# Casts of quantised x on ScalarE, a down stage that begins with half steps, and a last output sent by tile

### What is the reference?

```python
def _act_fake_quant(x, clip_factor):
    scale = jax.nn.sigmoid(clip_factor) * jnp.max(jnp.abs(x)) / QMAX
    return jnp.clip(_ste_round(x / scale), -QMAX - 1.0, QMAX) * scale
...
xq = _act_fake_quant(x, clip_x[0])
gate = jnp.einsum('bsh,ih->bsi', xq, _weight_fake_quant(w_gate))
up = jnp.einsum('bsh,ih->bsi', xq, _weight_fake_quant(w_up))
h = _act_fake_quant(jax.nn.silu(gate) * up, clip_down[0])
return jnp.einsum('bsi,hi->bsh', h, _weight_fake_quant(w_down))
...
x = x + jnp.tanh(g_ffn[0]) * _L0_ffn_ref(_layernorm(x, axis=-1), ...)
```

### What does the change do?

The casts of x for chunks 1 to 15 move from VectorE to ScalarE, behind silu of units 3 and 5. Step 0 of the down stage has its int8 and its bf16 made in two halves of 128 tokens. The scale chain runs ahead of ones and sdiag on VectorE, and TensorE's product of the two comes behind step 0. The last step's two output tiles are sent by two DMAs of 256 KB.

```diff
@@ -467,7 +468,7 @@
                         load_h(n + RING)
                     n += 1
             for n in range(4):
-                sp.wait_ge(y_out[n], 16 * STEPS // 4)
+                sp.wait_ge(y_out[n], 16 * STEPS // 4 + (16 if n == (STEPS - 1) % 4 else 0))
 
 
         @block.gpsimd
@@ -588,9 +589,15 @@
             for n in range(2):
                 pool.wait_ge(x2_in[n], 16 * CH // 2)
             for q, (c, half) in enumerate(STEPS_AT):
-                pool.wait_ge(y_scaled, 2 * q + 2)
-                nc.gpsimd.dma_start(x_out[c][:, 2 * half:2 * half + 2, :], y_of(q),
-                                    accum_op=ALU.add).then_inc(y_out[q % 4], 16)
+                if q < STEPS - 1:
+                    pool.wait_ge(y_scaled, 2 * q + 2)
+                    nc.gpsimd.dma_start(x_out[c][:, 2 * half:2 * half + 2, :], y_of(q),
+                                        accum_op=ALU.add).then_inc(y_out[q % 4], 16)
+                else:
+                    for s in range(2):
+                        pool.wait_ge(y_scaled, 2 * q + s + 1)
+                        nc.gpsimd.dma_start(x_out[c][:, 2 * half + s, :], y_of(q)[:, s, :],
+                                            accum_op=ALU.add).then_inc(y_out[q % 4], 16)
 
 
         @block.tensor
@@ -904,24 +911,29 @@
                 chunk(c, c % 2)
 
 
-            pe.wait_ge(b2_step, 5)
-            pe.wait_ge(const_made, 3)
-            pe.wait_ge(h_made, IB * CH)
-            nc.tensor.matmul(score[:, 3, :], ones[:], sdiag[:], start=True, stop=True).then_inc(sd_mm, 1)
-
+            def output_scales():
+                pe.wait_ge(b2_step, 9)
+                pe.wait_ge(const_made, 3)
+                nc.tensor.matmul(score[:, 3, :], ones[:], sdiag[:], start=True, stop=True).then_inc(sd_mm, 1)
 
             def down(q, half):
-                pe.wait_ge(hq_made, q + 1)
+                if q:
+                    pe.wait_ge(hq_made, q + 1)
                 for s in range(2):
+                    if q == 0:
+                        pe.wait_ge((hq_first, hq_made)[s], 1)
                     wait(pe, y_scaled, 2 * q + s - 3)
                     for it in range(IB):
                         last = nc.tensor.matmul(work[:, 2 * half + s, :], hq[:, half, it, s * P:(s + 1) * P],
                                                 Wd_T[:, it, :], start=(it == 0), stop=(it == IB - 1))
                     last.then_inc(d_mm, 1)
 
+            pe.wait_ge(h_made, IB * CH)
             pe.wait_ge(w_in, 16 * (IB + DB))
             for q in range(STEPS):
                 down(q, q % 2)
+                if q == 0:
+                    output_scales()
 
 
         @block.scalar
@@ -1219,9 +1231,20 @@
 
             pair = [[work[:, 0, :]], [work[:, 2, :]], [score[:, 0, :]]]
 
+            def cast_x(c, half):
+                act.wait_ge(xq_step, 4 * c + 2 * half + 2)
+                if c == 1:
+                    act.wait_ge(xqt_mm, 2)
+                else:
+                    act.wait_ge(xqt_in, 64 * (c - 1))
+                two = slice(2 * half, 2 * half + 2)
+                nc_a.activation(xq[:, two], xq_i8[:, two], ACT.Copy).then_inc(xq_made, 1)
+
             def chunk(c, down=None):
                 for it in range(IB):
                     silu(c, it)
+                    if c < CH - 1 and it in (3, 5):
+                        cast_x(c + 1, it // 2 - 1)
                     if down is not None and it == 4:
                         weight_units(IB + down, 1, sd[:, down:down + 1])
                     if down is not None and it == 6:
@@ -1237,7 +1260,7 @@
                 chunk(c, c - 1 if 0 < c <= DB else None)
 
 
-            act.wait_ge(b2_step, 8)
+            act.wait_ge(b2_step, 4)
             act.wait_ge(h_made, IB * CH)
             n = 0
             for q, (c, half) in enumerate(STEPS_AT):
@@ -1248,7 +1271,13 @@
                 else:
                     h = hs[:, c % KEPT, half]
                 wait(act, hq_made, q - 1)
-                nc_a.activation(hi8[:, q % 2], h, ACT.Copy, scale=scl[:, 3:4]).then_inc(hi8_made, 1)
+                if q == 0:
+                    for s in range(2):
+                        part_of = slice(s * P, (s + 1) * P)
+                        nc_a.activation(hi8[:, 0, :, part_of], h[:, :, part_of], ACT.Copy,
+                                        scale=scl[:, 3:4]).then_inc((hi8_first, hi8_made)[s], 1)
+                else:
+                    nc_a.activation(hi8[:, q % 2], h, ACT.Copy, scale=scl[:, 3:4]).then_inc(hi8_made, 1)
 
 
         @block.vector
@@ -1619,12 +1648,8 @@
                 v.tensor_scalar(xq_i8[:, j, :], x2[:, c % 2, j, :], stat2[:, 0, t], rstd2[:, t],
                                 ALU.subtract, ALU.mult).then_inc(xq_step, 1)
 
-            def cast_x(c, half):
-                dve.wait_ge(xq_step, 4 * c + 2 * half + 2)
-                if c == 1:
-                    dve.wait_ge(xqt_mm, 2)
-                elif c > 1:
-                    dve.wait_ge(xqt_in, 64 * (c - 1))
+            def first_cast(half):
+                dve.wait_ge(xq_step, 2 * half + 2)
                 two = slice(2 * half, 2 * half + 2)
                 v.tensor_copy(xq[:, two], xq_i8[:, two]).then_inc(xq_made, 1)
 
@@ -1660,13 +1685,11 @@
                         weight_rates(IB + down, 1)
                     if more and it < 4:
                         quantise_tile(c + 1, it)
-                    elif more and it < 6:
-                        cast_x(c + 1, it - 4)
 
             for half in range(2):
                 for j in (2 * half, 2 * half + 1):
                     quantise_tile(0, j)
-                cast_x(0, half)
+                first_cast(half)
             dve.wait_ge(xqt_mm, 2)
             v.tensor_copy(xqT[:, 0, :, 2 * P:], score[:, 3, :].bitcast(bf16).rearrange("p (a k) -> p a k", a=DB)
                           ).then_inc(xqt_first, 1)
@@ -1676,23 +1699,30 @@
 
             dve.wait_ge(h_max, PAIRS * CH)
             v.tensor_reduce(gm[:, 1:2], hmax[:].rearrange("p c n -> p (c n)"), AX.X, ALU.max).then_inc(b2_step, 1)
+            dve.wait_ge(b2_red, 1)
+            v.tensor_scalar(scl[:, 2:3], gmr[:, 1:2], gates[:, 3:4], None, ALU.mult).then_inc(b2_step, 1)
+            dve.wait_ge(b2_step, 2)
+            v.tensor_scalar(scl[:, 4:5], scl[:, 2:3], 1.0 / QMAX, None, ALU.mult).then_inc(b2_step, 1)
+            dve.wait_ge(b2_step, 3)
+            v.reciprocal(scl[:, 3:4], scl[:, 4:5]).then_inc(b2_step, 1)
+            v.tensor_scalar(scl[:, 5:6], scl[:, 4:5], gates[:, 1:2], None, ALU.mult).then_inc(b2_step, 1)
             dve.wait_ge(gu_mm, IB * CH)
             v.memset(ones[:], 1.0).then_inc(const_made, 1)
             for d in range(DB):
                 v.tensor_scalar(sdiag[:, d * P:(d + 1) * P], ident[:], sd[:, d:d + 1], None,
                                 ALU.mult).then_inc(b2_step, 1)
-            dve.wait_ge(b2_red, 1)
-            v.tensor_scalar(scl[:, 2:3], gmr[:, 1:2], gates[:, 3:4], None, ALU.mult).then_inc(b2_step, 1)
-            dve.wait_ge(b2_step, 6)
-            v.tensor_scalar(scl[:, 4:5], scl[:, 2:3], 1.0 / QMAX, None, ALU.mult).then_inc(b2_step, 1)
-            dve.wait_ge(b2_step, 7)
-            v.reciprocal(scl[:, 3:4], scl[:, 4:5]).then_inc(b2_step, 1)
-            v.tensor_scalar(scl[:, 5:6], scl[:, 4:5], gates[:, 1:2], None, ALU.mult).then_inc(b2_step, 1)
-            dve.wait_ge(b2_step, 9)
-            dve.wait_ge(sd_mm, 1)
-            v.tensor_scalar(sdrow[:], score[:, 3, :], scl[:, 5:6], None, ALU.mult).then_inc(sdrow_made, 1)
-            dve.wait_ge(sdrow_made, 1)
-
+
+            def first_halves():
+                for s in range(2):
+                    part_of = slice(s * P, (s + 1) * P)
+                    dve.wait_ge((hi8_first, hi8_made)[s], 1)
+                    v.tensor_copy(hq[:, 0, :, part_of], hi8[:, 0, :, part_of]).then_inc((hq_first, hq_made)[s], 1)
+
+            def output_row():
+                dve.wait_ge(b2_step, 5)
+                dve.wait_ge(sd_mm, 1)
+                v.tensor_scalar(sdrow[:], score[:, 3, :], scl[:, 5:6], None, ALU.mult).then_inc(sdrow_made, 1)
+                dve.wait_ge(sdrow_made, 1)
 
             def cast(q, half):
                 dve.wait_ge(hi8_made, q + 1)
@@ -1708,10 +1738,12 @@
                     v.tensor_tensor(y_of(q)[:, s, :], work[:, 2 * (q % 2) + s, :], sdrow[:],
                                     ALU.mult).then_inc(y_scaled, 1)
 
-            cast(0, 0)
+            first_halves()
             for q in range(STEPS):
                 if q + 1 < STEPS:
                     cast(q + 1, (q + 1) % 2)
+                if q == 0:
+                    output_row()
                 scale(q)
 
 
```

More of the change, by code:

```diff
@@ L252, in build @@
         h_in = [sem(f"h_in{n}") for n in range(RING)]
+        hi8_first, hq_first = map(sem, ("hi8_first", "hq_first"))
         hi8_made, hq_made, d_mm, y_scaled = map(sem, ("hi8_made", "hq_made", "d_mm", "y_scaled"))
```

### Where does the old version spend its time?

One profiled execution on the slowest core, in us unless ns is written; L12 is line 12 of the kernel. 1 busy time (PEld: TensorE's weight loads), 2 busy tenths in 40 slices (PEclk: granted clock), 3 DMA queues, 4 the chain that ended last, 5 costly groups with the idle time before them and its releaser, 6 DMA issues. The chain is left out here.

```text
span 1183.4 us, 17590 instructions
## 1 busy us (share of the span) xinstructions
PE 1100.7 (93%) x6473; PEld 547.1 (46%) x6473; DVE 911.7 (77%) x1348; ACT 722.8 (61%) x1154; POOL 535.3 (45%) x413
## 2 busy tenths in 40 slices
PE   4998999999999999999999769999999999799997
PEld 4554555545554455545554334434444444344443
DVE  4796788778877888877878469989999998656663
ACT  4667778787878878787775334454333333555551
POOL 2066897778877797778876500000000000022231
PEclk9999999999999999999999879999999999899999
DMA  8125655775557655675444536877766220799997
GB/s 272 56 45 140 151 114 144 183 176 115 129 154 185 152 119 150 154 178 125 95 93 111 118 138 207 304 243 245 223 249 223 71 71 18 278 293 312 312 244 107
DMA packets 248624, 198.17 MB, mean 167 GB/s; under 512 B 225624, under 2 KB 226137, under 8 KB 237146
## 3 DMA queue, kind: packets, MB, share of 16 engines
q1 hardware_dynamic: 242298, 180.26, 53.5%
q0 software_dynamic: 4608, 16.78, 7.8%
q10 hardware_dynamic: 1632, 0.01, 0.1%
HBM read 78.63 MB, written 64.25 MB: 121 GB/s over the span
## 5 line engine op out<-in xcount | busy, mean ns | idle before, releaser
L885 PE MATMUL work<-xqT,W_T 128*128 128x512 bf16 x1024 | 235.9, 382 | 5.9 <-DVE hs L1645 5.1
L1218 ACT ACTIVATE sil<-work,wsc 128x512 f32<-128x512 f32 x128 | 87.9, 687 | 123.8 <-PE work L885 122.6
L885 PEld LDWEIGHTS work<-xqT,W_T 128*128 128x128 bf16 x1024 | 97.4, 98 | 137.0 <-DVE hs L1645 14.0
L524 POOL TENSOR_TENSOR Pl<-Pr,Ph 128x1232 f16<-128x1232 f32 x64 | 155.1, 2435 | 5.3 <-ACT Ph L988 5.3
L918 PE MATMUL work<-Wd_T,hq 128*128 128x512 bf16 x704 | 154.2, 382 | 2.9 <-DVE hq L1700 2.9
L585 POOL PARTITION_ALL_REDUCE gmr<-gm x1 | 0.4, 354 | 326.5 <-DVE gm L1678 326.5
L517 POOL TENSOR_TENSOR Pr<-Pr,r 128x1232 f32<-128x1232 f32 x64 | 144.0, 2251 | 5.0
L1358 DVE TENSOR_REDUCE mx<-score 128x8 f32<-128x616 f32 x128 | 101.2, 791 | 30.9 <-PE score L735 30.8
L1645 DVE SCALAR_TENSOR_TENSOR hs<-work,wsc,sil 128x512 f32<-128x512 f32 x128 | 95.5, 747 | 33.3 <-ACT sil L1218 33.3
L510 POOL TENSOR_TENSOR fd<-Pr 128x624 f32<-128x624 f32 x45 | 68.3, 1517 | 98.2 <-ACT Pr L980 98.2
L1650 DVE TENSOR_REDUCE hmax<-hs 128x1 f32<-128x1024 f32 x96 | 108.6, 1131 | 3.3
(11 more groups left out here) (207 smaller groups left out, 2188.2 us busy)
## 6 DMA issues: line engine op xcount, KB each, us to landing
h_dram<-hs SPq DMA_DIRECT2D x20, 1408.0 KB, 7.8
hl<-h_dram SPq DMA_DIRECT2D x15, 1408.0 KB, 12.2
xs<-in_x SPq DMA_DIRECT2D x16, 1024.0 KB, 4.9
out_x<-xs SPq DMA_DIRECT2D x16, 1024.0 KB, 5.8
x<-out_x SPq DMA_DIRECT2D x16, 1024.0 KB, 10.9
out_x<-y POOLq DMA_DIRECT2D x16, 512.0 KB, 11.7
out_x<-y_more POOLq DMA_DIRECT2D x16, 512.0 KB, 11.6
hl_more<-h_dram SPq DMA_DIRECT2D x5, 1408.0 KB, 11.4
```

Source lines behind the costliest of these rows:

```text
L524: nc.gpsimd.tensor_tensor(by_head(Pl[:, n, :H * KEYS], KEYS), by_head(Pr[:, j, :]), by_head(Ph[:, n, :H * KEYS], KEYS), ALU.subtract).then ...
L885: last = nc.tensor.matmul(psum, W_T[:, k, kb, it * P:(it + 1) * P], xqT[:, half, kb, :], start=(kb == 0), stop=(kb == DB - 1))
L1218: nc_a.activation(sil[:, it % 2, :], gate, ACT.Silu, scale=wsc[:, 0, it:it + 1]).then_inc(sil_made, 1)
```

### How long did it take before?

| what | value |
| --- | --- |
| time, median of 3 | 1184.06 us |
| profiled execution | 1185.24 us, its span 1183.4 us |
| TensorE / VectorE / ScalarE / GpSimd busy | 93% / 77% / 61% / 45% |
| granted TensorE clock, whole span | 0.979 |
| TensorE idle before L885, work banks | 5.9 us, of it 5.1 us for VectorE's hs |
| TensorE busy, 858 to 1011 us (153 us) | 153.00 us at a granted clock of 1.00 |
| TensorE busy, 1020 to 1170 us (150 us) | 149.20 us at a granted clock of 0.98 |
| a chunk with a block of w_down, same unit to same unit (754.66 to 775.62) | 20.96 us |
| a later chunk, likewise (975.60 to 994.79) | 19.19 us |

### What happened to the run time?

Run time stayed within half a per cent, down by 0.41%.

The changed kernel takes 1179.93 us, the median of 16 runs (1175.80 to 1186.88), beside 1184.71 us for the kernel before in 16 runs (1181.25 to 1191.76). The ratio is 0.9959, 95% interval 0.9942 to 0.9975: between 3.0 and 6.9 us faster. Timed a second time, beside the kernel before once more, it came to 0.9965 (0.9951 to 0.9979). The profiled execution took 1180.1 us, its span 1178.3 instead of 1183.4 us.

The account below looks back on a forecast made before the run. It took TensorE's waits on VectorE's hs to bound gate and up, the path scale chain, hi, hq, TensorE the seam, and the last store the end. Savings 2.0 + 1.2 + 1.0 = 4.2 us gave 1179.9 us, between 1177.3 and 1183.2.

Parts of the forecast that it names:

- 2.0 us in the gate and up stage: Gate and up stage: without VectorE's casts, 0.5 us saved in each of four chunks that also quantise w_down.
- 1.2 us at the seam between the stages: Seam: TensorE starts the down stage some 2.2 us sooner, against 1.0 us for the moved product; net 1.2 us.
- 1.0 us at the end: Last store: first tile sent sooner leaves half the bytes behind the last product; 1.0 us saved, issue not shrinking.
- the right chain: Four w_down chunks: ScalarE waits 1.84 us for VectorE's reciprocal; TensorE waits for hs; reciprocal some 0.5 us sooner without casts.
- the cast behind the reciprocal: Four w_down chunks: after the reciprocal VectorE spends 0.68 us on a cast ahead of the next hs.
- step 0 was to start 2.2 us sooner: Seam: halved hi and hq, and sdiag out of the scale chain's way, start TensorE's down stage some 2.2 us sooner.
- was to cost 1.0 us: Seam: product of ones and sdiag, moved behind step 0 into TensorE's busy stretch, estimated at 1.0 us at full clock.
- the first matmuls run at half the clock either way: Start of down stage: first matmuls at half clock either way, then TensorE continuous, so the net 1.2 us reaches the end.
- The slower outcome, 1185.5 us: Whole kernel: casts hold up silu where ScalarE casts w_down, product costs its full 2 us; ends at 1185.5 us.

### Why was the prediction right, and where it missed?

The prediction said 1179.9 us, as the sum of 2.0 us in the gate and up stage, 1.2 us at the seam between the stages, and 1.0 us at the end. The kernel took 1179.93 us, from 1184.71 us. The sum held, one of its three terms did not. That forecast and median agree so closely is partly luck: the errors of the terms, +0.4, -0.5 and +0.1 us by the profiles, cancel, the forecast started from a median of 1184.06 us instead of 1184.71, and the gain itself is known only as 3.0 to 6.9 us.

**The main cause of the gain is the first of the two casts, in the four chunks that also quantise w_down.** Each of them takes 20.35 us instead of 20.95 us, 0.60 us less, 2.4 us in all, about half of the 4.8 us measured. Ten other chunks keep their 19.19 us to the hundredth, though VectorE is relieved of two casts of 0.68 to 0.69 us in each: they were not what TensorE waited for there. With both casts moved and nothing else changed, the four chunks took 20.35 to 20.36 us.

**Why it is that cast.** In these chunks ScalarE waits for VectorE's reciprocal before it can quantise w_down, and silu of the next units stands behind that work; VectorE's hs, which needs silu, then comes late, and TensorE waits for the bank. The first cast stands ahead of the reciprocal on VectorE, the second behind it. With only the first moved, the reciprocal and silu of unit 7 behind it came 0.60 us sooner and the four chunks took 20.36 us; with only the second moved both stayed where they were and the chunks took 20.96. The prediction named the right chain and said 0.5 us per chunk, worked out from the cast's 0.68 us; the chunks gained 0.60. It also listed the cast behind the reciprocal as a cost, and that step was wrong: it was worth nothing.

**The seam between the stages was mis-sized, 0.7 us instead of 1.2, and most of the 0.7 is not its own.** Its parts: step 0 was to start 2.2 us sooner, and it started 2.14 us sooner. The product of ones and sdiag, moved from idle time into TensorE's busy stretch, was to cost 1.0 us, and it cost 0.86 us. The step that failed was that the first matmuls run at half the clock either way, taken to mean equally long. The clock rose 4.2 us after step 0's first matmul in the kernel before, and 5.4 us after it in the changed kernel (5.2 us in a second trace). Half of the difference is lost time, 0.6 us.

The full loss is larger, as the casts changed the seam too. With the casts alone moved, and with the first alone, step 0 starts where it did before, but the clock rises 3.3 and 3.2 us after its first matmul, and the way from silu of the last unit to the last output tile is 162.26 and 162.25 us instead of 162.74. So 0.5 of the 0.7 us came with the casts. Against these two, the new seam, at 162.03 and 161.93 us, gained 0.2 to 0.3 us. Counted from silu of the last unit, the rise comes at 11.8 and 11.7 us with the old seam and at 11.8 and 11.6 us with the new one. Step 0 began 2.14 us sooner and the rise stayed in place, so half of the 2.14 us was lost at half clock, and 0.86 us went to the product. Why the rise stayed there is open.

**What was given back could be had.** With the rest of the change kept and the product alone put back ahead of step 0, step 0 starts 0.37 us later, since the product isn't quite done. But the product no longer stands between the matmuls of the down stage, the clock rises 1.2 and 1.4 us after step 0's first matmul, and the way from silu of the last unit to the last output tile is 159.51 and 159.60 us, 2.4 us less than in the changed kernel. The kernel then took 1178.25 us beside 1179.93; the traces, two of each kernel, show the difference clearly; the times only lean that way, as their intervals overlap. Making step 0's inputs in halves, with the scale chain ahead of sdiag, was the right half of that part of the change. Putting the product behind step 0 was the wrong half.

**The tail held.** The last issue takes 0.86 us whatever its size, as the prediction said; from there to the end the kernel takes 7.4 to 7.6 us in four profiles with one store of 512 KB and 6.3 to 6.5 us in four with two of 256 KB. That is 1.1 us, where 1.0 was taken. No run changed the store alone, but behind the last output tile nothing else differs.

**The slower outcome, 1185.5 us, did not come.** It needed the casts to hold up silu where ScalarE also casts w_down, and the product of ones and sdiag to cost its full 2 us. The product cost 0.86 us. The cast behind silu 3 fits the gap of 1.04 us between two silu: silu 4 starts 7.02 us into the fourth chunk in both kernels. The cast behind silu 5 does hold up silu 6, which starts 11.32 instead of 10.79 us into it. But hs of unit 6 comes behind the reciprocal on VectorE anyway, and it starts 12.58 instead of 13.78 us into the chunk.

The Trainium skill, TensorE: Matmul & The Clock Gate, Part 1, says that the throttled state is the default, that activity releases it, and that the point of release varies from run to run. The traces agree on the first two: the granted clock is 0.50 after idle time and rises only after TensorE works again. From run to run, the rise moved by 0.2 us in each of the two kernels that were profiled twice. The same page gives 426.7 ns between matmuls of 512 columns when cold and 215.7 ns when warm; here weight loads start 0.43 us apart in the half-clock stretch, and an estimate of 704 times 215.7 ns is 151.9 us, beside 152.1 us: what is left of 162.03 us in the changed kernel when step 0's start, half of the half-clock stretch and the product (6.38, 2.7 and 0.86 us) are taken off.

The Trainium skill, ScalarE: Activation LUTs, What ACT_TABLE_LOAD costs, gives 186 ns + 0.833 ns per element for an activation with immediate scale and bias. For the cast of 1,024 elements that makes an estimate of 1.04 us, and the trace has 1.04 and 1.05 us.

### What carries over to other kernels?

Look for work that stands ahead of the instruction that the other engines wait for; moving other work off the engine was worth nothing here. Of two equal casts one was worth 0.6 us a chunk and the other nothing, though moving it cut another engine's wait from 1.84 to 0.27 us. So follow the late buffer back to the last thing it waited for, and look at what precedes that in its engine's queue.

A small matmul in TensorE's idle time directly ahead of a long run can be worth more than its place suggests. Here it stayed out of the busy stretch, held the run back by 0.37 us, and brought the clock's rise from over 5 us behind the run's start to under 1.5. With 3.9 us of waiting behind it the rise came no sooner than without it. An earlier start of the run is worth only part of itself where the rise stays in place. So look at the granted clock on both sides, counted from an event ahead of the change, before such work is moved.

### What was not expected of the hardware?

The product of ones and sdiag, 2 records of 128x512 in f32, took 2.08 us when the granted clock was 0.50 and held the stream for 0.86 us at 1.00. Its 2 us of work at half clock, followed by step 0 after next to no pause, made the clock rise 1.2 and 1.4 us after step 0's first matmul. Where the product was followed by 2.9 or 3.9 us of waiting for hq, it came 4.1 to 4.2 or 3.2 to 3.3 us after; where there was no product, 5.2 and 5.4 us.

The clock fell 2.4 to 2.5 us after silu of the last unit in the two kernels whose chunks with w_down take 20.96 us, and 4.6 to 5.0 us after it in the six profiles of the others, though TensorE had its last gate and up matmul at the same distance from that silu. Counted from the first silu of the stage, all eight falls come at 313.6 to 314.4 us.

An accumulating store of half the bytes, with the same 0.86 us of issue, ended 1.1 us sooner.
